# The last pair's P turned on TensorE, its two modulated layers back to back, and the scores evacuated by VectorE in three rounds

**Profiler page.** One profiled execution on the slowest core, in us unless ns is written; L12 is line 12 of the kernel. 1 busy time (PEld: TensorE's weight loads), 2 busy tenths in 40 slices (PEclk: granted clock), 3 DMA queues, 4 the chain that ended last, 5 costly groups with the idle time before them and its releaser, 6 DMA issues.

```text
span 2268.5 us, 60851 instructions
## 1 busy us (share of the span) xinstructions
PE 2228.2 (98%) x22632; PEld 1977.9 (87%) x22632; DVE 1841.6 (81%) x6542; ACT 1537.9 (68%) x5654; POOL 1162.8 (51%) x976
## 2 busy tenths in 40 slices
PE   8999999999999999999999999999999999999996
PEld 7798898888888888988988988988988888889885
DVE  6888888888788888888888888888888888888883
ACT  6677676676676676776776766766766766766762
POOL 3554554554554545545545545545545545555452
PEclk9999999999999999999999999999999999999997
DMA  6666666766667666667667667567667666666663
GB/s 225 191 175 178 204 173 187 205 175 191 192 181 198 188 180 203 180 183 206 178 181 208 173 182 208 169 191 200 181 191 198 180 194 189 181 201 185 181 194 93
DMA packets 166713, 423.92 MB, mean 187 GB/s; under 512 B 15760, under 2 KB 32144, under 8 KB 149648
## 3 DMA queue, kind: packets, MB, share of 16 engines
q1 hardware_dynamic: 166416, 420.03, 64.1%
HBM read 251.93 MB, written 168.03 MB: 185 GB/s over the span
## 4 chain that ended last, share of the span: by engine, by line
PE 90%; DMA 4%; POOL 2%; DVE 2%; issue 1%; SPq 0%; ACT 0%; POOLq 0%; DVEq 0%
PE B L759 16%; PE A L721 10%; PE B L721 10%; PE B L723 10%; PE B L722 10%; PE A L723 10%; PE A L722 10%; PE att L784 9%; PE att L795 5%; DMA pT<-p_blocks 2%; POOL S L318 2%; DMA p_blocks<-pB 1%; DVE pB L566 1%; POOL yx L307 1%; DVE S L548 1%
## 5 line engine op out<-in xcount | busy, mean ns | idle before, releaser
L318 POOL TENSOR_TENSOR S<-S,rz 128x512 f32<-128x512 f32 x512 | 554.8, 1108 | 531.4 <-DVE rz L559 531.4
L409 ACT ACTIVATE S<-S,nmax 128x129 f32<-128x129 f32 x2048 | 794.5, 405 | 0.1
L548 DVE CUSTOM_DVE_ANT_0 S<-S,maskb 128x129 f32<-128x129 f32 x2048 | 622.9, 370 | 70.8 <-POOL S L361 70.2
L466 ACT ACTIVATE S<-att 128x1032 f32<-128x1032 f32 x256 | 265.9, 1039 | 563.5 <-PE att L784 563.5
L361 POOL TENSOR_SCALAR_AFFINE_SELECT S<-S 128x1024 f32<-128x1024 f32 x256 | 291.7, 1140 | 490.9 <-ACT S L466 490.9
L409 ACT ACTIVATION_READ_ACCUMULATOR S<-S,nmax 128x1 f32 x2048 | 415.3, 203 | 0.0
L566 DVE STREAM_TRANSPOSE pB<-S 128x2048 f32<-128x2048 f32 x128 | 295.2, 2307 | 78.9 <-POOL S L318 78.9
L721 PE MATMUL A<-yx_hi,l_hi 128*128 128x256 f32 x1024 | 288.8, 282 | 8.7 <-DVE yx_lo L510 8.7
L721 PE MATMUL A<-xT_hi,w_hi 128*128 128x256 f32 x1024 | 293.7, 287 | 0.5 <-DVE w_lo L510 0.5
L722 PE MATMUL A<-yx_lo,l_hi 128*128 128x256 f32 x1024 | 287.4, 281 | 0.0
L723 PE MATMUL A<-yx_hi,l_lo 128*128 128x256 f32 x1024 | 287.3, 281 | 0.0
(11 more groups left out here) (82 smaller groups left out, 5400.4 us busy)
## 6 DMA issues: line engine op xcount, KB each, us to landing
p_blocks<-pB SPq DMA_DIRECT2D x512, 256.0 KB, 4.1
pT<-p_blocks SPq DMA_DIRECT2D x128, 1024.0 KB, 5.9
xT<-in_xt SPq DMA_DIRECT2D x64, 512.0 KB, 5.0
xin<-in_x SPq DMA_DIRECT2D x64, 512.0 KB, 5.5
vrow<-v_rows SPq DMA_DIRECT2D x64, 512.0 KB, 4.1
out<-xb SPq DMA_DIRECT2D x64, 512.0 KB, 8.5
maskb<-in_mask SPq DMA_DIRECT2D x64, 128.0 KB, 8.5
S<-in_wqkv SPq DMA_DIRECT2D x4, 512.0 KB, 7.9
```

Source lines behind the costliest of these rows:

```text
L318: nc.gpsimd.tensor_tensor(s, s, rz[:, b, heads].unsqueeze(2).to_broadcast([P, HC, P]), ALU.mult).then_inc(norm_done, 1)
L409: last = nc.scalar.activation(S[b][:, h, :], S[b][:, h, :], ACT.Exp, bias=nmax[:, b, h:h + 1], accum_out=zsum[:, b, h:h + 1])
L466: nc.scalar.activation(S[n // 2][:, heads, :].rearrange("p (c j) k -> p j c k", c=2), scores[:, :, :, 0:KEYS], ACT.Copy, scale=QSCALE).the ...
L548: last = nc.vector.tensor_tensor_reduce(out=S[b][:, h, :], in0=S[b][:, h, :], in1=maskb[:, p.slot, b, :], scale=1.0, scalar=LOWEST, op0=AL ...
```

**Old kernel.**

| what | value |
|---|---|
| time, median of 3 runs (lowest, highest) | 2269.9 us (2268.71, 2276.1) |
| time of the profiled execution | 2270.28 us |
| its span in the profile | 2268.5 us |
| TensorE matmuls (PE) busy | 2228.2 us, 98% |
| TensorE weight loads (PEld) busy | 1977.9 us, 87% |
| VectorE (DVE) busy | 1841.6 us, 81% |
| ScalarE (ACT) busy | 1537.9 us, 68% |
| GpSimd (POOL) busy | 1162.8 us, 51% |
| granted TensorE clock, mean | 0.991 |

**Computes.**

```python
# attention
q, k, v = split(x @ c_attn_w + c_attn_b);  k_img, v_img = cond @ uk_w.T + uk_b, cond @ uv_w.T + uv_b
k, v = concat([k_img, k]), concat([v_img, v])                  # 129 keys
scores = q @ k.T / sqrt(32); scores = where(kj <= qi + 1, scores, -10000.0) + concat([0, mask])
x = x + (softmax(scores) @ v) @ c_proj_w + c_proj_b
# modulated layer
w = scale * weight * cond[:, None, :];  w = w * rsqrt(sum(w * w, axis=2) + 1e-8)
out = x + einsum('boi,bil->bol', w, x.reshape(b, 512, 128)).reshape(b, 128, 512)
```

**Modification.** Three things change. First, VectorE evacuates the scores, in three rounds of 3, 3 and 2 units of four heads instead of four rounds of two; its multiplication by a constant tile scales and zeroes above the diagonal in one, and GpSimd adds the -10000 above the diagonal to the mask's rows once a pair, instead of a causal select over all scores. Eight v matmuls instead of six stand behind each round. Second, the low part of x goes from VectorE to GpSimd. Third, the last pair's P is turned by TensorE transposes into PSUM and copied out by VectorE and ScalarE, without DMA; the modulated layer of the pair before it is put off until just before the last one, which gets other tiles (`y_hi`, `y_lo` over k, `late` over `att`). The last store is split in two. On VectorE some work within a step also changes order.

```diff
+        late = att[:, 2:4]
+        y_hi, y_lo = k_hi[:, :, :, 0:P], k_lo[:, :, :, 0:P]
+
+        def turned_bank(b, c):
+            return att[:, 2 + c % 2, :]
+
+        def turned_heads(b, c):
+            return turned_bank(b, c).rearrange("p (h i q) -> p i h q", h=HC, i=HC), pT[b][:, :, HC * c:HC * c + HC, :]
...
+        ROUNDS = (range(0, 3), range(3, 6), range(6, 8))
...
                     store(p.at(-2))
+                if not ahead:
+                    return
...
-            store(LAST)
+            for a in range(2):
+                cols = slice(2 * P * a, 2 * P * a + 2 * P)
+                sp.wait_ge(out_done, LAST.count(2, a + 1))
+                sp.dma_start(out_v[:, bass.ds(LAST.batch(), 2), cols],
+                             xb[:, LAST.slot, :, cols]).then_inc(stored[LAST.slot], 16)
...
+            pool.wait_ge(causal_ready, 2)
+
+            def floor_mask(p):
+
+                pool.wait_ge(mask_loaded[p.slot], p.dma())
+                rows = maskb[:, p.slot, :, 0:P]
+                nc.gpsimd.tensor_tensor(rows, rows, causal_floor[:].unsqueeze(1).to_broadcast([P, 2, P]),
+                                        ALU.add).then_inc(floor_done, 1)
...
+            def keep_xT_lo(p):
+                pool.wait_ge(xhi_done, p.count(1, 1))
+                nc.gpsimd.tensor_tensor(xT_lo[:, p.slot], xT[:], xT_hi[:, p.slot].bitcast(F32),
+                                        ALU.subtract).then_inc(xlo_done, 1)
...
             def step(p, back, ahead):
-                for b in range(2):
-                    for g in range(2):
-                        pool.wait_ge(s_kept, p.count(4, 2 * b + g + 1))
-                        s = S[b][:, 8 * g:8 * g + 8, 0:P]
-                        nc.gpsimd.affine_select(out=s, in_=s, compare_op=ALU.is_ge, fill=mask_out, base=0,
-                                                pattern=[[0, 8], [-1, P]], channel_multiplier=1)\
-                            .then_inc(sel_done, 1)
+                if ahead:
+                    keep_xT_lo(p.at(1))
                 if p.k == 1:
                     refine_demod_root()
                 normalize(p, 0, range(NC))
                 if back:
                     scale_y(p.at(-1), 0)
-                normalize(p, 1, range(0, 1))
+                if ahead:
+                    normalize(p, 1, range(0, 1))
                 if back:
                     scale_y(p.at(-1), 1)
-                normalize(p, 1, range(1, NC))
+                normalize(p, 1, range(1 if ahead else 0, NC))
+                if ahead:
+                    floor_mask(p.at(1))
                 add_bias(p)
...
-            def keep_yx_hi(q, b):
+            def keep_yx_hi(q, b, hi=yx_hi):
                 act.wait_ge(yx_done, q.count(2, b + 1))
-                nc.scalar.activation(yx_hi[:, :, b], yx[:, :, b], ACT.Copy).then_inc(yhi_done, 1)
+                nc.scalar.activation(hi[:, :, b], yx[:, :, b], ACT.Copy).then_inc(yhi_done, 1)
...
             def step(p, back, ahead):
                 if ahead:
                     keep_xT_hi(p.at(1))
-                for n in range(4):
-                    act.wait_ge(s_done, p.count(4, n + 1))
-                    if back and n % 2 == 0:
-                        act.wait_ge(blocks_done, p.at(-1).count(2, n // 2 + 1))
-                    heads = slice(8 * (n % 2), 8 * (n % 2) + 8)
-                    scores = att[:, :, 0:2 * KPAD].rearrange("p j (c k) -> p j c k", c=2)
-                    nc.scalar.activation(S[n // 2][:, heads, :].rearrange("p (c j) k -> p j c k", c=2),
-                                         scores[:, :, :, 0:KEYS], ACT.Copy, scale=QSCALE).then_inc(s_kept, 1)
-                    if not back and n < 2:
-                        keep_l_hi(n)
-                exps(p, 0, range(0, 12))
+                if not back:
+                    keep_l_hi(0)
+                    keep_l_hi(1)
+                cuts = (12, H) if ahead else (6, 12)
+                exps(p, 0, range(0, cuts[0]))
                 if back:
                     keep_aT_hi(p.at(-1), 0)
-                exps(p, 0, range(12, H))
+                exps(p, 0, range(cuts[0], cuts[1]))
                 if back:
                     keep_aT_hi(p.at(-1), 1)
+                if not ahead:
+                    exps(p, 0, range(cuts[1], H))
                 if not back:
                     keep_image(VIMG, vimgT, uvbias)
                 exps(p, 1, range(H))
...
+            def keep_turned(b, c):
+                act.wait_ge(turned, NC * b + c + 1)
+                src, dst = turned_heads(b, c)
+                nc.scalar.activation(dst, src, ACT.Copy).then_inc(turned_act, 1)
+
             run_pairs(step)
+            keep_turned(1, 0)
             keep_aT_hi(LAST, 0)
+            keep_turned(1, 2)
             keep_aT_hi(LAST, 1)
-            keep_yx_hi(LAST, 0)
-            keep_yx_hi(LAST, 1)
+            keep_yx_hi(LAST, 0, y_hi)
+            keep_yx_hi(LAST, 1, y_hi)
...
+            def keep_scores(p, r):
+                units = ROUNDS[r]
+                dve.wait_ge(s_done, p.count(3, r + 1))
+                if p.k == 0:
+                    dve.wait_ge(causal_ready, 2)
+                for b in range(2):
+                    kept = [n for n in units if n // NC == b]
+                    if not kept:
+                        continue
+                    first, at = kept[0] % NC, kept[0] - units[0]
+                    scores = att[:, :, KPAD * at:KPAD * (at + len(kept))].rearrange("p j (c k) -> p j c k", k=KPAD)
+                    heads = slice(HC * first, HC * (first + len(kept)))
+                    nc.vector.tensor_tensor(
+                        S[b][:, heads, :].rearrange("p (c j) k -> p j c k", j=HC), scores[:, :, :, 0:KEYS],
+                        causal_scale[:].unsqueeze(1).unsqueeze(1).to_broadcast([P, HC, len(kept), KEYS]),
+                        ALU.mult).then_inc(s_kept, len(kept))
+
+            def row_max(p, b, h0, h1):
+
+                dve.wait_ge(floor_done, p.count(1, 1))
+                dve.wait_ge(s_kept, p.count(8, NC * b + (h1 + HC - 1) // HC))
+                for h in range(h0, h1):
                     last = nc.vector.tensor_tensor_reduce(
                         out=S[b][:, h, :], in0=S[b][:, h, :], in1=maskb[:, p.slot, b, :], scale=1.0, scalar=LOWEST,
                         op0=ALU.add, op1=ALU.max, accum_out=pmax[:, b, h:h + 1])
-                if g == 0:
+                if h1 < H:
                     return
                 last.then_inc(rowmax_done, 1)
                 dve.wait_ge(rowmax_done, p.count(2, b + 1))
@@ -572,9 +634,14 @@
                 dve.wait_ge(proj_done, q.count(2, b + 1))
                 nc.vector.tensor_tensor(xb[:, q.slot, b], B[:, b, :], xb[:, q.slot, b], ALU.add).then_inc(x1_done, 1)
 
-            def keep_yx_lo(q, b):
+            def keep_yx_lo(q, b, hi=yx_hi, lo=yx_lo):
                 dve.wait_ge(yhi_done, q.count(2, b + 1))
-                splits_low(yx_lo[:, :, b], yx[:, :, b], yx_hi[:, :, b]).then_inc(ylo_done, 1)
...
+            def keep_turned(b, c):
+                dve.wait_ge(turned, NC * b + c + 1)
+                src, dst = turned_heads(b, c)
+                nc.vector.tensor_copy(dst, src).then_inc(turned_dve, 1)
...
-                row_max(p, 0, 0)
-                row_max(p, 0, 1)
-                row_max(p, 1, 0)
+                keep_scores(p, 0)
+                row_max(p, 0, 0, 6)
+                keep_scores(p, 1)
+                row_max(p, 0, 6, H)
+                keep_scores(p, 2)
                 make_vrow()
...
-                row_max(p, 1, 1)
+                keep_scores(p, 0)
+                row_max(p, 0, 0, 6)
+                keep_scores(p, 1)
+                row_max(p, 0, 6, H)
+                keep_scores(p, 2)
+                row_max(p, 1, 0, H)
+                if not ahead:
+                    return last_step(p)
...
                 invert_sum(p, 0)
                 if back:
+                    keep_v(p, 1)
                     keep_aT_lo(p.at(-1), 1)
-                    keep_v(p, 1)
                     first_residual(p.at(-1), 0)
                 transpose_blocks(p, 0)
...
                 if ahead:
                     keep_q_lo(p.at(1), 0)
-                if back:
-                    transpose_blocks(p, 1)
-                if ahead:
                     keep_q_lo(p.at(1), 1)
+                transpose_blocks(p, 1)
                 if p.k == 1:
                     dve.wait_ge(dn_newton, 4)
                 demodulate(p.at(-1), A)
...
+            def last_step(p):
+                keep_v(p, 0)
+                keep_aT_lo(p.at(-1), 0)
+                keep_v(p, 1)
+                invert_sum(p, 0)
+                keep_aT_lo(p.at(-1), 1)
+                first_residual(p.at(-1), 0)
+                first_residual(p.at(-1), 1)
+                keep_turned(0, 0)
+                keep_turned(0, 1)
+                invert_sum(p, 1)
+                keep_turned(0, 2)
+                keep_turned(0, 3)
```

(123 more changed lines are left out.)

**After the run.** Run time went down by 1.2%.

The changed kernel takes 2243.82 us (median of 4 runs, 2236.25 to 2245.71) against 2269.31 us before (4 runs). The medians are 25.5 us or 1.1% apart, two and a half times the 9.9 us that were forecast; the ratio of the runs is 0.9875 with a 95% interval of 0.9845 to 0.9906. The profiled executions have spans of 2241.0 and 2268.5 us, 27.5 us apart.

A forecast was written before the change was run, and what follows sets the result against it. The prediction took TensorE, busy 98% of the span, to bound the kernel. It summed 13 us less at the end and 3 more in the middle to 2260 us, range 2251 to 2286; faster 0.60, within 0.3% 0.18, slower 0.22.

The forecast's parts named there:

- 13 us less at the end: End of the kernel: 12 us saved by turning the last P without DRAM, perhaps half a microsecond by the split store.
- the term for the middle: Middle pairs: moving the score evacuation to VectorE pays nothing by itself, costs 0 to 0.1 us a pair, 3 us in all.
- The cover: Middle rounds: eight v matmuls, about 2.13 us, hide VectorE's evacuation of three units, 1.8 to 2.1 us, with hardly anything spare.
- VectorE's work was put at 32 us a pair: Middle pairs: VectorE's busy time rises from 29 to about 32 us a pair, staying below the pair's 35.
- the way of P through DRAM: Last pair: 14.2 us from last VectorE turn to P's landing give way to transposes and a copy, about 2 us; saves 12.
- the split store: End of the kernel: splitting the last store may give half a microsecond.
- the postponed layer: End: the layer of the pair before fills the 6.4 us from last residual to last layer instead of costing time.
- The strongest way to the slow side: Middle pairs: GpSimd's low part of x slows each first evacuation; TensorE waits 0.6 us in 63 pairs, 38 us more, about 2295.
- the like-sized row: Profile row of the kernel before, from which GpSimd's low part of x was put at some 2.4 us.

**Why the direction was right and the size wrong.**

The forecast was 2260 us: 13 us less at the end, 3 more in the middle. Measured were 2243.8 us, from 2269.3. The profiled spans differ by 27.5 us: 17.5 less in the 61 middle pairs, 16.4 less at the end, 6.4 more at the start. So the end was forecast in kind and nearly in size; the gain of the middle, the larger one, was not forecast at all.

**The main cause of the larger gain: fewer changes of TensorE between 32-row and 128-row matmuls.** The step that failed is the term for the middle, 3 us more. Its reason was that TensorE bounds the middle, so the new evacuation "pays nothing by itself there; it can only cost"; going from four rounds to three was given no price. The reason holds for the move between engines: with VectorE evacuating but four rounds as before, a pair took 34.44 us from its first score matmul to the next pair's (score to score), against 34.37 in the kernel before, and the kernel 2268.7 us. But the three rounds came in the same change, and they shorten TensorE's own stream. Every passage from score matmuls (q by k, 32 rows) to the v matmuls behind a round (128 rows) and back costs about 0.33 us: doubling these passages in the kernel before, with nothing else changed, lengthened a pair by 1.33 us for four of them. One passage less took 0.29 us off a pair on the mean (34.37 to 34.08; 0.36 against the changed kernel with four rounds), and 17.5 us off the run, where 3 us more were forecast.

The numbers that hid it were 0.82 us for two score units and 1.60 us for six v matmuls. The forecast divided them and got 0.27 us a v matmul and 2.13 us for eight; eight took 2.07, and two more v matmuls in a round cost 0.47 us. Part of each figure was paid once a round, and a sum that keeps the work but drops a round has to drop that part too.

**Three rounds alone did not pay.** Three rounds with ScalarE evacuating and GpSimd selecting made the kernel slower, 2342.0 us and 35.53 us a pair: three of a pair's four selects each hold up one row maximum (1.2 us instead of 0.28), the maxima of the first sequence end 10.3 us after the first score instead of 8.8, and TensorE waits at the output projection and the layer behind it. Cutting the selects to the rounds changed little (2338.3 us, the maxima still at 10.3). With the multiplication on VectorE there is no select, and the maxima end at 8.5 us. So neither part alone shortens a pair, and together they do. The changed kernel also moves the low part of x and reorders VectorE's work; what these add is not separated.

| score to score, us | four rounds | three rounds |
|---|---|---|
| ScalarE evacuates, GpSimd selects | 34.37 | 35.53 |
| VectorE evacuates and masks | 34.44 | 34.08 |

**The cover was judged rightly.** The forecast had 1.8 to 2.1 us of evacuation under 2.13 us of v matmuls; it was 1.77 under 2.07, and TensorE waited 0.6 us for it in the whole run. VectorE's work was put at 32 us a pair and came to 29.6 (1892.9 over 64), since without the selects the mean row maximum fell from 370 to 293 ns.

**The end: right mechanism, 13 us forecast, 16.4 measured.** Replacing the way of P through DRAM by transposes and copies was put at 12 us. From the normalised P to the last attention matmuls it took 2.5 us instead of 14.2, 11.7 less, so that term was right in size too. What the sum lacked lies around it: the normalised P was ready 1.7 us sooner, the last attention matmuls took 0.9 us less (1.08 us instead of 1.94, at a granted clock of 1.00 instead of 0.50), and 2.1 us came behind them, of which 0.5 were forecast for the split store. Without the gap, TensorE ran the last projection and layers at a granted clock of 1.00 instead of 0.79; what that alone was worth was not separated. With P sent through DRAM again and all else kept, the kernel took 2257.2 us, 13.4 more, and the end 69.9 us as before. The forecast let the postponed layer fill the 6.4 us between the last residual and the last layer without a gain of its own; nothing measured speaks against it, since the end with P through DRAM kept the postponed layer and gained nothing.

**The start was left out of the sum** and cost 6.4 us. The second pair's scores waited 6.8 us for the low part of q instead of 3.8, also in two further runs of the changed kernel, one in four rounds and one with P through DRAM; the first score came 3.4 us later here, but only 0.7 to 0.8 later in those two, whose third pair was just as late. What delays the start was not separated.

**The strongest way to the slow side did not come about.** The low part of x takes GpSimd 2.39 us, close to the 2.4 read from the like-sized row, but it did not meet the evacuations: but for the first two and the last pair, it ended 0.1 to 0.4 us before the first of them began (at 2.39 us from 1129.92, then 1132.44, in one middle pair), and none of 1548 elements took more than 1.77 us. So this way was missed narrowly, and whether one would slow the other was not tested. At 2295 us it also lay outside the forecast's own range of 2251 to 2286.

**What to carry to other kernels.**

Where TensorE bounds a loop, count the passages between matmuls of different row tiling as work: read their price from two kinds of round in the trace, and try fewer, longer rounds. Before giving a round more units, look at what follows its evacuation: the gain came only in the kernel where the chain evacuation, mask, maximum was shorter too. At the end of a program, look at the granted clock behind a long wait of TensorE as well as at the wait: here it was 0.79 on the mean with the wait and 1.00 without.

**What the runs showed of the hardware that was not expected.**

- A passage from 32-row score matmuls to 128-row v matmuls and back costs about 0.33 us here; a single v matmul between scores took 0.43 us in the chain, where one more in a running group cost about 0.23. From a v matmul to another 128-row matmul in another tile it was 0.23 us too, from start to start.
- A GpSimd select in SBUF stops a row maximum of VectorE (0.28 us, two inputs in SBUF) until it is done: 1.17 to 1.22 us. Without the selects the mean of the 2048 maxima fell from 370 ns to 293. The Trainium skill, "SBUF — State Buffer", has the port pair that VectorE and GpSimd share as an exclusive lock held for the whole instruction (Terms); the trace agrees: in the kernel with three rounds on ScalarE two selects ran back to back from 1173.25 us and one from 1176.62, and the three long maxima began at 1173.27, 1174.42 and 1176.80.
- While the kernel with P through DRAM waited for it, TensorE was busy 3.69 us of the 10 from 2225 to 2235 us, and the granted clock there was 0.50 (the lower of its two levels, 1.2 GHz). In the changed kernel, which has no such wait, TensorE was busy all the time from 2220 to 2237 us at 1.00 (2.4 GHz).
